# Filler products beside attention issued as four 128x32 column tiles

## The chip, the cores and the metric

One Trainium2 chip, all 8 of its cores. Every core runs the same program on its own 4 of 32 sequences; nothing passes between cores. The metric is device microseconds (us) of the slowest core, and lower is better.

## The reference

One sandwich transformer layer on x of 32 x 2048 x 1024, float32 (16 heads of 64, hidden size 3072, weights of the second half given as integers):

```python
def attn(x):                       # per sequence
    q, k, v = x@Wq+bq, x@Wk+bk, x@Wv+bv        # 16 heads of 64
    p = softmax(q @ k.T / sqrt(64))
    return (p @ v) @ Wo + bo
def ffn(x):                        # w_* are int * 1/127
    return (silu(x @ w_gate.T) * (x @ w_up.T)) @ w_down.T
x = x + layernorm(attn(layernorm(x)))
x = x + layernorm(ffn(layernorm(x)))
```

## The kernel before

A core's 4 sequences are 16 blocks of 512 tokens. All products are bf16 with 512 moving columns and fp32 sums in PSUM, which has 8 banks of 128 x 512.

The order of each engine's work is written out by hand by one Python program: `q.pe`, `q.dve`, `q.act`, `q.pool` and `q.dma` append an instruction to that engine's list, with the semaphore values that it waits for. Nothing is reordered later, so the order of the calls is the order of TensorE.

A short prologue makes keys and values of the first sequence. Then comes the attention loop: for each block 64 steps, 1,024 in all. A step treats two key tiles of one pair of heads and puts this on TensorE, in this order:

- `qk_step(i+1)` (L841): the scores of the step after, 4 products with 64 rows of contraction each, in two pairs. A pair works side by side on the two halves of the rows: tiling 64 x 128. ScalarE takes the exponential of each pair (L846) into `e_t`, and the next scores into the same bank wait for it.
- `pv_step(i)`: the values (L867), 8 products with 32 result columns each, four side by side on the four quarters of the columns: tiling 128 x 32, two groups of four. Then the softmax denominators (L877), 4 products of the same tiling, one group of four.
- two gaps. In each a chunk of other work may stand, the *filler*: 8 products of tiling 128 x 128 that add up into one bank. Fillers are the projections to K and Q (`kq_chunk`, L476) and V (`v_chunk`, L516) of a later block, and of earlier blocks the output projection (`o_chunk`, L652), gate and up (`gu_chunk`, L696) and down (`d_chunks`, L784, thirds of 24 products). Fillers use banks 6 and 7 in turn (`next_bank`); attention uses banks 0 to 5.

A chunk can also be 8 transposes of 128 x 128 (`transpose_chunk`, L429). `lay` deals the chunks out to 128 gaps per block. By the lists there are 720 chunks of gate and up (15 blocks of 48), 336 of down (14 of 24), 120 of the output (15 of 8) and 304 of K, V and Q (12 blocks of 24 and 16 more), 1,480 chunks or 11,840 products in the loop.

Each product is a weight load and a matmul, two instructions on TensorE's list. Weights of the fillers come through a ring of 512 KB transfers on SyncE's queue (L248). After the loop a tail of some 200 us finishes the last two blocks.

Of the kernel before, what the change touches and what calls it, by code (L numbers as in the profile page):

```python
# [12 lines left out]
D = 1024  # L13
# [6 lines left out]
NHC = FF // 128  # L20
# [78 lines left out]
def build_program(nseq=NSEQ):  # L99
# [24 lines left out]
    wd_t = sb("wd_t", [128, NHC * D], BF16)  # L124
# [38 lines left out]
    q = Queues()  # L163
# [110 lines left out]


    bank_free = [[] for _ in range(8)]
    fill = {"banks": [6, 7], "i": 0}

    def next_bank():
        b = fill["banks"][fill["i"] % len(fill["banks"])]  # L280
# [141 lines left out]
    def transpose_chunk(get, dst, t4, fm_tok, on_scalar):  # L422
# [18 lines left out]
            fm_tok.append(te)  # L441
        return Chunk(go)


    s_kst = [q.sem("s_kst%d" % i) for i in range(4)]
    kst_n = {"n": 0}
# [20 lines left out]
    def kq_chunk(kind, blk, oc):  # L467
        key = (kind, blk, oc // 2)

        def go():  # L470
            b = next_bank()
            w = unit_ap(key)
            fm = ln1_fm[blk]
            for di in range(8):
                o0 = (oc % 2) * 1024 + di * 128
                tp = q.pe(lambda e, o0=o0, di=di: e.matmul(  # L476
                    bank(b), w[:, o0:o0 + 128], fm[:, di * 512:(di + 1) * 512],
                    start=(di == 0), stop=(di == 7)),
                    [unit_ready(key)] + ln1_tok[blk] + bank_free[b] if di == 0 else (),
                    sig=(di == 7))  # L480
            unit_done(key, tp)
            if kind == "q" and oc == 7:
                fm_free[id(fm)] = [tp]
                if 1 <= blk <= 3:
                    h_gate.append(tp)
            sl = kst_n["n"] % 4
            kst_n["n"] += 1
            dst = kst[:, sl * 512:(sl + 1) * 512]
            bias = (bkt if kind == "k" else bqt)[:, oc:oc + 1]
            need = [tp, kst_tok[sl], t_bk, t_bq]  # L490
            if blk <= 4 and oc % 2:
                te = q.dve(lambda e: e.tensor_scalar(dst, bank(b), bias, None, ALU.add), need)
            else:
                te = q.act(lambda e: e.activation(dst, bank(b), AF.Identity, bias=bias), need)
            bank_free[b] = [te]
            s, g = blk // 4, blk % 4
            if kind == "k":
                d = KD[s * NPAIR + oc][:, g * 512:(g + 1) * 512]
            else:
                d = QD[blk * NPAIR + oc]  # L500

            def store():
                kst_tok[sl] = q.dma(lambda e: e.dma_start(out=d, in_=dst), s_kst[sl], [te])
            defer(1, store)
        return Chunk(go, [key])

    def v_chunk(blk, n, t4):
        keys = [("v", blk, 2 * n), ("v", blk, 2 * n + 1)]

        def go():  # L510
            b = next_bank()
            fm = ln1_fm[blk]
            for di in range(8):
                w = unit_ap(keys[di // 4])
                d0 = (di % 4) * 512
                tp = q.pe(lambda e, w=w, d0=d0, di=di: e.matmul(  # L516
                    bank(b), fm[:, di * 512 + t4 * 128:di * 512 + (t4 + 1) * 128],
                    w[:, d0:d0 + 512], start=(di == 0), stop=(di == 7)),
                    [unit_ready(keys[0]), unit_ready(keys[1])] + ln1_tok[blk] + bank_free[b]
                    if di == 0 else (), sig=(di == 7))  # L520
            unit_done(keys[0], tp)
            unit_done(keys[1], tp)
            sl = vst_n["n"] % 3
            vst_n["n"] += 1
            dst = vst[:, sl * 512:(sl + 1) * 512]
            te = q.dve(lambda e: e.tensor_tensor(  # L526
                dst, bank(b), bvb[:, n * 512:(n + 1) * 512], ALU.add),
                [tp, vst_tok[sl], t_bv[0]])
            bank_free[b] = [te]
            s, kt = blk // 4, 4 * (blk % 4) + t4  # L530
            p0 = s * NPAIR + 4 * n
            d = VD[p0:p0 + 4, :, kt * 128:(kt + 1) * 128].rearrange("j p c -> p j c")

            def store():
                vst_tok[sl] = q.dma(lambda e: e.dma_start(
                    out=d, in_=dst.rearrange("p (j c) -> p j c", c=128)), s_vst[sl], [te])
            defer(1, store)
        return Chunk(go, keys)
# [102 lines left out]
    def o_chunk(blk, t4, n):  # L641
        keys = [("o", blk, 2 * n), ("o", blk, 2 * n + 1)]

        def go():
            if t4 == 0 and n == 0:
                for task in norm_tasks[blk]:
                    ensure(task)
            b = next_bank()
            for di in range(8):
                w = unit_ap(keys[di // 4])  # L650
                d0 = (di % 4) * 512
                tp = q.pe(lambda e, w=w, d0=d0, di=di: e.matmul(  # L652
                    bank(b), attn_t[:, di * 512 + t4 * 128:di * 512 + (t4 + 1) * 128],
                    w[:, d0:d0 + 512], start=(di == 0), stop=(di == 7)),
                    [unit_ready(keys[0]), unit_ready(keys[1])] + attn_tok[blk] + bank_free[b]
                    if di == 0 else (), sig=(di == 7))
            unit_done(keys[0], tp)
            unit_done(keys[1], tp)
            if t4 == 3 and n == 1:
                attn_free[:] = [tp]  # L660
                o_done.add(blk)
            who = ("o", blk, t4)
            if n == 0:
                of_take(who)
            dst = of_ap(who)[:, n * 512:(n + 1) * 512]
            te = q.dve(lambda e: e.tensor_tensor(dst, bank(b), bob[:, n * 512:(n + 1) * 512],
                                                 ALU.add), [tp, t_bv[1], of_free[of_slot[who]]])
            bank_free[b] = [te]
            o_tok.setdefault((blk, t4), []).append(te)
            if n == 1:  # L670
                lno_tasks[(blk, t4)] = start_task(lno_task(blk, t4))
                of_task[of_slot[who]] = lno_tasks[(blk, t4)]
        return Chunk(go, keys)
# [14 lines left out]
    def gu_chunk(blk, hc, which):  # L688
        key = ("g", blk, hc)

        def go():
            b = next_bank()
            w = unit_ap(key)
            for di in range(8):
                o0 = which * 1024 + di * 128
                tp = q.pe(lambda e, o0=o0, di=di: e.matmul(  # L696
                    bank(b), w[:, o0:o0 + 128], ln3_t[:, di * 512:(di + 1) * 512],
                    start=(di == 0), stop=(di == 7)),
                    [unit_ready(key)] + ln3_tok[blk] + bank_free[b] if di == 0 else (),
                    sig=(di == 7))  # L700
            unit_done(key, tp)
            sl = hc % 2
            th = th_t[:, sl * 512:(sl + 1) * 512]
            if which == 0:
                tt = q.act(lambda e: e.activation(th, bank(b), AF.Tanh, scale=0.5 * QSC),  # L705
                           [tp, th_free[sl]])
                pump(1)
                t1 = q.dve(lambda e: e.scalar_tensor_tensor(  # L708
                    th, th, 1.0, bank(b), ALU.add, ALU.mult), [tt])
                bank_free[b] = [t1]  # L710
                gate["t1"] = t1
            else:
                dst = h_t[:, hc * 512:(hc + 1) * 512]
                te = q.dve(lambda e: e.scalar_tensor_tensor(  # L714
                    dst, th, 0.5 * QSC * QSC, bank(b), ALU.mult, ALU.mult),
                    [tp, gate["t1"]] + h_gate + h_free)
                th_free[sl] = te
                bank_free[b] = [te]
                h_tok[blk] = te
                if hc == NHC - 1:  # L720
                    fm_free[id(ln3_t)] = [tp]
        return Chunk(go, [key])
# [42 lines left out]
    def d_chunks(blk, t4):  # L765
        state = {}

        def piece(n, third):
            def go():
# [11 lines left out]
                            s_xf[sl], [xf_free[sl], x1_stored[(blk, t4)]])  # L781
                b = state["b"]
                for hc in range(8 * third, 8 * third + 8):
                    tp = q.pe(lambda e, hc=hc: e.matmul(  # L784
                        bank(b), h_t[:, hc * 512 + t4 * 128:hc * 512 + (t4 + 1) * 128],
                        wd_t[:, hc * D + n * 512:hc * D + (n + 1) * 512],
                        start=(hc == 0), stop=(hc == NHC - 1)),
                        [h_tok[blk]] + [cast_tok[("d", i)] for i in range(12)] + bank_free[b]
                        if hc == 0 else (), sig=(hc == NHC - 1))
                if third == 2:  # L790
# [282 lines left out]
    s_tok[1] = bank_free[2] + bank_free[3]  # L1073


    qk_step(0)
    for b in range(nblk):
        place = phases[b]
# [26 lines left out]


    fill["banks"] = [6, 7, 0, 1, 2, 3]
    for j in range(2):
        bank_free[2 * j] = list(s_tok[j])
        bank_free[2 * j + 1] = list(s_tok[j])  # L1110
# [62 lines left out]
```

How the kernel before makes its waits and increments, by code:

```python
            def body(eng):  # L73
                held = {}
                for fn, toks, sem, amt in steps:
                    for s, v in toks:
                        if held.get(s.name, 0) < v:
                            eng.wait_ge(s.handle, v)
                            held[s.name] = v
                    inst = fn(eng)
                    if sem is not None:
                        inst.then_inc(sem.handle, amt)
```

## Time and profile before

| | |
|---|---|
| median of 3 runs | 4784.07 us (4781.3 to 5096.04) |
| profiled execution | 4784.27 us, span of its slowest core (6) 4782.7 us |
| spans of the 8 cores | 4759.9 to 4782.7 us |
| TensorE busy | 4462.7 us (93%) |
| ScalarE busy | 2610.5 us (55%) |
| VectorE busy | 2104.5 us (44%) |
| mean granted TensorE clock, by core | 0.981 to 0.983 of full |

All rows are of core 6 of the profiled execution, in us from the first instruction. The span is 1.6 us short of the execution's own time; what lies around it is taken as fixed. A matmul row gives the start of the first of a run, the time to the modelled end of the last (which lies past the start of what follows) and the count, so distances between starts are read, not lengths. A weight load has rows of its own (PEld) and overlaps matmuls.

### The profile page before, as it was taken

The page shows a single profiled execution, that of the slowest core. Times are in us where ns is not written, and L with a number is a line of the kernel's source. Part 1 is how long each engine was busy: PE and PEld are TensorE (multiplying, and loading weights), DVE is VectorE, ACT ScalarE, POOL GpSimd, SP SyncE. Part 2 cuts the span into 40 slices and gives each one's busy share as a digit, 9 for nine tenths or more (in the row PEclk, how much of TensorE's full clock was granted, in tenths as well). Part 3 has the DMA queues.
Part 4 walks back from the last instruction along what each step waited for, and adds up shares of the span by engine and source line. Part 5 has one row for each costly group of instructions (what it writes and reads, how often), then busy time and mean ns, then how long its engine had stood idle before and what let it go on. Part 6 is the DMA issues. An engine that isn't in the chain of part 4 may idle for free.

```text
span 4782.7 us, 83991 instructions; the slowest of 8 cores (4759.9 to 4782.7 us)
## 1 busy us (share of the span) xinstructions
PE 4462.7 (93%) x30720; PEld 1661.7 (35%) x30720; DVE 2104.5 (44%) x3115; ACT 2610.5 (55%) x3097; POOL 349.6 (7%) x828
## 2 busy tenths in 40 slices
PE   6887899999999999999999999999999999999999
PEld 3322233333333333333333333333333333333334
DVE  3334345453453534435344453444535454545453
ACT  1365655556565565655556555565555656565621
POOL 1001001010010100101000010000101010101010
PEclk9998999999999999999999999999999999999999
DMA  7478844444454353544435444453443343434332
GB/s 170 125 163 200 199 147 154 159 147 154 134 174 150 133 175 123 179 145 146 163 122 191 140 147 156 145 164 132 154 159 140 127 147 125 150 123 151 121 126 103
DMA packets 296400, 712.77 MB, mean 149 GB/s; under 512 B 93568, under 2 KB 142720, under 8 KB 295552
## 3 DMA queue, kind: packets, MB, share of 16 engines
q1 hardware_dynamic: 291360, 679.59, 42.8%
q0 software_dynamic: 4640, 27.79, 3.8%
q8 instruction: 257, 4.21, 0.4%
q14 instruction: 143, 1.17, 0.1%
HBM read 611.33 MB, written 138.41 MB: 157 GB/s over the span
## 4 chain that ended last, share of the span: by engine, by line
PE 82%; DMA 6%; DVE 5%; ACT 4%; issue 3%; SPq 1%; POOL 0%; DVEq 0%; ACTq 0%; POOLq 0%
PE ps L696 27%; PE ps L784 13%; PE ps L841 10%; PE ps L867 10%; PE ps L476 8%; PE ps L652 5%; PE ps L516 4%; PE ps L877 4%; DMA xin<-x 3%; ACT e_t L846 3%; DMA xr<-x 1%; DVE bst L343 1%; DVE bst L344 1%; DVE th_t L708 1%; DMA v_d<-vst 1%
## 5 line engine op out<-in xcount | busy, mean ns | idle before, releaser
L846 ACT ACTIVATE e_t<-ps 128x1024 bf16<-128x1024 f32 x2048 | 1974.8, 1023 | 1038.8 <-PE ps L841 1038.8
L696 PE MATMUL ps<-ln_t,ring 128*128 128x512 bf16 x6144 | 1442.7, 387 | 129.3 <-DVE th_t L708 107.6
L696 PEld LDWEIGHTS ps<-ln_t,ring 128*128 128x128 bf16 x6144 | 573.7, 99 | 960.4 <-issue 361.3
L784 PE MATMUL ps<-wd_t,h_t 128*128 128x512 bf16 x3072 | 703.3, 380 | 7.8 <-DVE h_t L714 6.5
L841 PE MATMUL ps<-kv_t 64*128 64x512 bf16 x4096 | 640.4, 384 | 62.8 <-ACT e_t L846 56.0
L867 PE MATMUL ps<-e_t,kv_t 128*32 128x512 bf16 x8192 | 633.9, 386 | 25.6 <-DVE on_t L897 25.6
L708 DVE SCALAR_TENSOR_TENSOR th_t<-th_t,ps 128x512 f32<-128x512 f32 x384 | 259.2, 675 | 797.4 <-ACT th_t L705 797.2
L705 ACT ACTIVATE th_t<-ps 128x512 f32<-128x512 f32 x384 | 229.3, 597 | 457.1 <-PE ps L696 454.8
L906 DVE RECIPROCAL dn_t<-dn_t 128x128 f32<-128x128 f32 x512 | 461.5, 927 | 6.6
L784 PEld LDWEIGHTS ps<-wd_t,h_t 128*128 128x128 bf16 x3072 | 283.0, 98 | 409.3 <-issue 97.4
L877 PE MATMUL ps<-e_t,ones 128*32 128x512 bf16 x4096 | 400.2, 380 | 1.4 <-DVE dn_t L898 1.4
L352 POOL TENSOR_SCALAR rs<-mv 128x1 f32<-128x1 f32 x256 | 68.1, 266 | 4072.2 <-DVE mv L345 4071.9
L714 DVE SCALAR_TENSOR_TENSOR h_t<-th_t,ps 128x512 bf16<-128x512 f32 x384 | 260.4, 678 | 224.1 <-PE ps L696 222.8
L476 PE MATMUL ps<-ln_t,ring 128*128 128x512 bf16 x1408 | 329.0, 380 | 0.2 <-DVE ln_t L439 0.2
L841 PEld LDWEIGHTS ps<-kv_t 64*128 64x128 bf16 x4096 | 128.1, 94 | 505.0 <-issue 500.1
L867 PEld LDWEIGHTS ps<-e_t,kv_t 128*32 128x32 bf16 x8192 | 124.4, 94 | 448.1 <-issue 448.1
L652 PE MATMUL ps<-ring,attn_t 128*128 128x512 bf16 x1024 | 239.8, 386 | 8.1 <-DVE attn_t L910 8.1
L897 DVE COPY on_t<-ps 128x512 f32<-128x512 f32 x128 | 88.3, 690 | 313.0 <-PE ps L877 313.0
L795 ACT ACTIVATE of_t<-ps 128x512 f32<-128x512 f32 x128 | 76.5, 597 | 267.0 <-PE ps L784 256.5
L343 DVE BATCH_NORM_STATS2 bst<-of_t 128x6 f32<-128x512 f32 x128 | 87.2, 681 | 269.7 <-ACT of_t L795 269.4
L476 PEld LDWEIGHTS ps<-ln_t,ring 128*128 128x128 bf16 x1408 | 126.4, 98 | 188.2 <-issue 56.2
L526 DVE TENSOR_TENSOR vst<-ps,bvb 128x512 bf16<-128x512 f32 x128 | 87.3, 684 | 234.6 <-PE ps L516 191.6
(63 smaller groups left out, 2514.5 us busy)
## 6 DMA issues: line engine op xcount, KB each, us to landing
ring<-wgu_bf SPq DMA_DIRECT2D x384, 512.0 KB, 3.7
kv_t<-k_d SPq DMA_DIRECT2D x128, 512.0 KB, 4.1
kv_t<-v_d SPq DMA_DIRECT2D x128, 512.0 KB, 6.0
xr<-x SPq DMA_DIRECT2D x70, 512.0 KB, 6.5
ring<-wo_bf SPq DMA_DIRECT2D x64, 512.0 KB, 3.3
x_d<-xr SPq DMA_DIRECT2D x64, 512.0 KB, 4.2
xf<-x_d SPq DMA_DIRECT2D x64, 512.0 KB, 5.3
out<-xf SPq DMA_DIRECT2D x64, 512.0 KB, 3.0
```

Of the source, the lines that this page charges most:

```text
L476: tp = q.pe(lambda e, o0=o0, di=di: e.matmul(bank(b), w[:, o0:o0 + 128], fm[:, di * 512:(di + 1) * 512], start=(di == 0), stop=(di == 7)), ...
L652: tp = q.pe(lambda e, w=w, d0=d0, di=di: e.matmul(bank(b), attn_t[:, di * 512 + t4 * 128:di * 512 + (t4 + 1) * 128], w[:, d0:d0 + 512], st ...
L696: tp = q.pe(lambda e, o0=o0, di=di: e.matmul(bank(b), w[:, o0:o0 + 128], ln3_t[:, di * 512:(di + 1) * 512], start=(di == 0), stop=(di == 7 ...
L705: tt = q.act(lambda e: e.activation(th, bank(b), AF.Tanh, scale=0.5 * QSC), [tp, th_free[sl]])
L708: t1 = q.dve(lambda e: e.scalar_tensor_tensor(th, th, 1.0, bank(b), ALU.add, ALU.mult), [tt])
L714: te = q.dve(lambda e: e.scalar_tensor_tensor(dst, th, 0.5 * QSC * QSC, bank(b), ALU.mult, ALU.mult), [tp, gate["t1"]] + h_gate + h_free)
L784: tp = q.pe(lambda e, hc=hc: e.matmul(bank(b), h_t[:, hc * 512 + t4 * 128:hc * 512 + (t4 + 1) * 128], wd_t[:, hc * D + n * 512:hc * D + (n ...
L841: tp = q.pe(lambda e, lo=lo, hi=hi, kt=kt, j=j, hd=hd: e.matmul(bank(2 * j + hd), kv_t[lo:hi, base + kt * 128:base + (kt + 1) * 128], kv_t ...
L846: te = q.act(lambda e, j=j, sl=sl: e.activation(e_t[:, sl * 1024:(sl + 1) * 1024], ps[:, 1024 * j:1024 * (j + 1)], AF.Exp, scale=0.125), [ ...
L867: q.pe(lambda e, hd=hd, sl=sl, kt=kt, va=va, p0=p0: e.matmul(ps[p0:p0 + 32, 2048:2560], kv_t[:, va:va + 32], e_t[:, sl * 1024 + hd * 512:s ...
L877: tp = q.pe(lambda e, hd=hd, sl=sl, p0=p0: e.matmul(ps[p0:p0 + 32, 2560:3072], ones, e_t[:, sl * 1024 + hd * 512:sl * 1024 + (hd + 1) * 51 ...
L906: t = q.dve(lambda e, d=d: e.reciprocal(d, d), [to, tb])
```

## The change

A helper `mm` takes the place of `q.pe(... e.matmul(bank(b), ...))` in the five kinds of filler. While `fill["tiled"]` is set, that is from the first scores of the attention loop to its end, each product of 128 x 128 weights becomes four products of 128 x 32 weights, one per quarter of the result's columns (partitions 32c to 32c+31 of the same bank), with the same 512 moving columns. The wait stands before the first of the four, the signal behind the last. Transposes, prologue and tail keep full products, and the order of all work stays.

```diff
-    fill = {"banks": [6, 7], "i": 0}
+    fill = {"banks": [6, 7], "i": 0, "tiled": False}
...
+    def mm(b, lhs, rhs, first, end, after=(), sig=False):
+
+        if not fill["tiled"]:
+            return q.pe(lambda e: e.matmul(bank(b), lhs, rhs, start=first, stop=end), after, sig)
+        for c in range(4):
+            tp = q.pe(lambda e, c=c: e.matmul(
+                ps[32 * c:32 * c + 32, 512 * b:512 * (b + 1)], lhs[:, 32 * c:32 * c + 32], rhs,
+                start=first, stop=end), after if c == 0 else (), sig and c == 3)
+        return tp
...
-                tp = q.pe(lambda e, o0=o0, di=di: e.matmul(
-                    bank(b), w[:, o0:o0 + 128], fm[:, di * 512:(di + 1) * 512],
-                    start=(di == 0), stop=(di == 7)),
+                tp = mm(b, w[:, o0:o0 + 128], fm[:, di * 512:(di + 1) * 512], di == 0, di == 7,
                     [unit_ready(key)] + ln1_tok[blk] + bank_free[b] if di == 0 else (),
                     sig=(di == 7))
...
+    fill["tiled"] = True
     qk_step(0)
...
     fill["banks"] = [6, 7, 0, 1, 2, 3]
+    fill["tiled"] = False
```

The other four kinds of filler (`v_chunk`, `o_chunk`, `gu_chunk`, `d_chunks`) are rewritten in the same way.

## Rows read from the trace of the kernel before

**Rows 1.** The page, busy time, share of the span and instructions of each engine.
```profile
PE 4462.7 (93%) x30720; PEld 1661.7 (35%) x30720; DVE 2104.5 (44%) x3115; ACT 2610.5 (55%) x3097; POOL 349.6 (7%) x828
```

**Rows 2.** Attention loop's stretch: length, busy PE PEld DVE ACT POOL, clock, DMA.
```profile
200.10:4572.00 4371.90, 4119.96 (x29075) 1504.26 (x29076) 1931.89 (x2843) 2551.16 (x3014) 299.81 (x711) 0.98 0.47 151
```

**Rows 3.** Waits of PE in that stretch: us in total, times, longest.
```profile
PE ps L696 <- DVE th_t L708: 107.6, 40, 7.6
PE ps L841 <- ACT e_t L846: 56.0, 119, 0.9
```

**Rows 4.** Timeline of PE, a step with two filler chunks: start, length, what.
```profile
1178.08 0.60 PE L841 MATMUL ps<-kv_t 64*128 64x512 bf16 x4
1178.62 0.62 PE L867 MATMUL ps<-e_t,kv_t 128*32 128x512 bf16 x8
1179.06 0.39 PE L877 MATMUL ps<-e_t,ones 128*32 128x512 bf16 x4
1179.38 3.63 PE L696 MATMUL ps<-ln_t,ring 128*128 128x512 bf16 x16
1182.94 0.61 PE L841 MATMUL ps<-kv_t 64*128 64x512 bf16 x4
```

**Rows 5.** Timeline of PE, a step with one chunk, then one with transposes.
```profile
794.61 0.61 PE L841 MATMUL ps<-kv_t 64*128 64x512 bf16 x4
...
795.91 1.90 PE L476 MATMUL ps<-ln_t,ring 128*128 128x512 bf16 x8
797.75 0.61 PE L841 MATMUL ps<-kv_t 64*128 64x512 bf16 x4
...
799.05 0.62 PE L429 MATMUL ps<-ident,lnb 128*128 128x128 bf16 x8
799.50 1.89 PE L476 MATMUL ps<-ln_t,ring 128*128 128x512 bf16 x8
```

**Rows 6.** Timeline of PE, denominators and fillers behind them: the first, the last.
```profile
223.45 0.39 PE L877 MATMUL ps<-e_t,ones 128*32 128x512 bf16 x4
223.77 1.90 PE L476 MATMUL ps<-ln_t,wd_t 128*128 128x512 bf16 x8
...
4565.30 0.39 PE L877 MATMUL ps<-e_t,ones 128*32 128x512 bf16 x4
4565.62 1.90 PE L696 MATMUL ps<-ln_t,ring 128*128 128x512 bf16 x8
```

**Rows 7.** Timeline of PE, a filler that a wait holds, with the waits.
```profile
1164.61 0.39 PE L877 MATMUL ps<-e_t,ones 128*32 128x512 bf16 x4
1168.32 0.58 PE L696 MATMUL ps<-ln_t,ring 128*128 128x512 bf16 x1 [3.32 <-DVE th_t L708]
```

**Rows 8.** Timeline of PE, transposes between fillers.
```profile
1200.56 0.61 PE L429 MATMUL ps<-ident,lnb 128*128 128x128 bf16 x8
1203.72 1.89 PE L696 MATMUL ps<-ln_t,ring 128*128 128x512 bf16 x8 [2.56 <-DVE th_t L708]
1205.45 0.61 PE L429 MATMUL ps<-ident,lnb 128*128 128x128 bf16 x8
```

**Rows 9.** Timeline of the weight loads in the step of Rows 5.
```profile
795.15 0.12 PEld L867 LDWEIGHTS ps<-e_t,kv_t 128*32 128x32 bf16 x8 [0.42 <-issue]
795.38 0.11 PEld L877 LDWEIGHTS ps<-e_t,ones 128*32 128x32 bf16 x4
```

**Rows 10.** Timeline of ACT, the two exponentials of the step of Rows 5.
```profile
795.42 1.93 ACT L846 ACTIVATE e_t<-ps 128x1024 bf16<-128x1024 f32 x2
```

**Rows 11.** The page, the DMA queue of TensorE's instructions: packets, MB, share.
```profile
q8 instruction: 257, 4.21, 0.4%
```

**Rows 12.** A stretch at half clock (columns as Rows 2), and PE in it.
```profile
200.50:204.50 4.00, 3.04 (x20) 0.70 (x18) 0.13 (x1) 3.68 (x4) 0.00 (x0) 0.50 0.30 98
...
203.44 1.05 PE L867 MATMUL ps<-e_t,kv_t 128*32 128x512 bf16 x8
204.27 0.65 PE L877 MATMUL ps<-e_t,ones 128*32 128x512 bf16 x4
```

More of the change, by code:

```diff
@@ L515, in go @@
                 d0 = (di % 4) * 512
-                tp = q.pe(lambda e, w=w, d0=d0, di=di: e.matmul(
-                    bank(b), fm[:, di * 512 + t4 * 128:di * 512 + (t4 + 1) * 128],
-                    w[:, d0:d0 + 512], start=(di == 0), stop=(di == 7)),
+                tp = mm(b, fm[:, di * 512 + t4 * 128:di * 512 + (t4 + 1) * 128],
+                    w[:, d0:d0 + 512], di == 0, di == 7,
                     [unit_ready(keys[0]), unit_ready(keys[1])] + ln1_tok[blk] + bank_free[b]
@@ L651, in go @@
                 d0 = (di % 4) * 512
-                tp = q.pe(lambda e, w=w, d0=d0, di=di: e.matmul(
-                    bank(b), attn_t[:, di * 512 + t4 * 128:di * 512 + (t4 + 1) * 128],
-                    w[:, d0:d0 + 512], start=(di == 0), stop=(di == 7)),
+                tp = mm(b, attn_t[:, di * 512 + t4 * 128:di * 512 + (t4 + 1) * 128],
+                    w[:, d0:d0 + 512], di == 0, di == 7,
                     [unit_ready(keys[0]), unit_ready(keys[1])] + attn_tok[blk] + bank_free[b]
@@ L695, in go @@
                 o0 = which * 1024 + di * 128
-                tp = q.pe(lambda e, o0=o0, di=di: e.matmul(
-                    bank(b), w[:, o0:o0 + 128], ln3_t[:, di * 512:(di + 1) * 512],
-                    start=(di == 0), stop=(di == 7)),
+                tp = mm(b, w[:, o0:o0 + 128], ln3_t[:, di * 512:(di + 1) * 512], di == 0, di == 7,
                     [unit_ready(key)] + ln3_tok[blk] + bank_free[b] if di == 0 else (),
@@ L783, in go @@
                 for hc in range(8 * third, 8 * third + 8):
[L784 to L787, printed above, removed]
+                    tp = mm(b, h_t[:, hc * 512 + t4 * 128:hc * 512 + (t4 + 1) * 128],
+                        wd_t[:, hc * D + n * 512:hc * D + (n + 1) * 512], hc == 0, hc == NHC - 1,
                         [h_tok[blk]] + [cast_tok[("d", i)] for i in range(12)] + bank_free[b]
```

## The prediction

> **What bounds the kernel now.** I read the page's engine shares first, then the attention loop as one stretch, the waits in it, and single steps in PE's timeline. TensorE is busy 93% of the span, ScalarE 55%, VectorE 44% [rows 1]. The loop takes 4,372 of 4,783 us at a granted clock of 0.98 [rows 2], so TensorE runs at the upper of its levels (2.4 GHz) nearly throughout. Its longest waits in the loop are 107.6 us behind VectorE in 40 places and 56.0 us behind the exponentials in 119 [rows 3]: a few per cent of 4,372. TensorE's own issue sets the time, and what an ordinary step costs there is what counts.
>
> The step with two chunks lasts 1182.94 - 1178.08 = 4.86 us [rows 4], the one with a single chunk 797.75 - 794.61 = 3.14 us [rows 5]. Eight more products cost 1.72 us, so a product costs 0.216. In the longer step 16 products take 3.56 us up to the next scores, and 16 x 0.216 = 3.46 of that is pace: 0.10 is left. The two pairs of scores take 0.54 up to the values, 0.11 over their pace. The two groups of values take 0.44 up to the denominators [rows 4], or 0.22 a group: nothing is left over. The one group of denominators takes 0.32 up to the filler, 0.10 over. So there are three pauses of about 0.105 us in a step, just where the tiling changes (64x128, 128x32, 128x128), and none where only the operands do (values to denominators, transposes to filler: 8 transposes in 0.45 us, the filler right behind, rows 5).
>
> **The change, part by part.**
>
> *The pause between denominators and filler goes.* Both are then 128x32. Walking through PE's timeline step by step up to the last scores, 918 steps have a filler straight behind the denominators; the first and the last are in [rows 6], each with 0.32 from start to start. In 39 of the 918 the filler starts later than 0.33, held by another wait, as at 1164.61, where VectorE frees the bank 3.7 us on [rows 7]. There the pause lies under the wait and its removal gives nothing. The pauses from filler to scores and from scores to values stay, since 128x32 to 64x128 is a change as well. So 879 x 0.105 = 92.3 us less.
>
> *Transposes now change the tiling.* They stay 128x128. Behind the denominators (65 steps) and ahead of scores they pay what they paid before. Between fillers they pay newly. In the walk, 43 runs of transposes stand right behind a filler and 39 right before one. In 10 of the 43 and 26 of the 39 a bank wait is there already (1200.56 to 1203.72, of which 0.45 is the transposes' own work), which covers a pause; the second transpose of that stretch comes 1.73 = 8 x 0.216 behind its filler and has no cover [rows 8]. That leaves 33 + 13 = 46 new pauses: + 46 x 0.105 = 4.8 us.
>
> *A product becomes four.* The loop has 1,480 chunks or 11,840 products. Each was one load and one matmul and becomes four and four, 71,040 instructions more. What does a group of four cost against the 0.216 of a product? The nearest row is the values: 0.22 a group at a reading of 0.01 us, so the same to some 4 ns [rows 4]. Their weights hide as well: the four loads of the denominators start at 795.38, while the second group of values has yet to run, and take 0.11 [rows 9]. I take 0.216, an added cost of nothing; the cover is the preceding group, and each load takes less than one group. The bound above is no cover at all, 0.11 us on each group, or 1,302 us. The bound below is the same 0.216: a group streams the same 512 columns, and I see nothing to make it faster.
>
> Against this stands a rule of the Trainium skill, "TensorE: Matmul & The Clock Gate", Part 3, Measured speedup vs the span model: three column tiles with 512 moving columns ran only 2.38 times as fast as one behind the other. By it three tiles cost 3 / 2.38 = 1.26 products; a group of four at that price would take 0.272 us, and the sum would come to about 5,365 us. The 0.44 us for two groups of four does not agree, and that group is far closer to this kernel's use, so the rule gets a small chance below.
>
> *What comes next on the path.* The shorter step needs its exponentials sooner. With two chunks they have over two microseconds to spare. In the tightest ordinary step, with one chunk and a K evacuation on ScalarE, they end at 795.42 + 1.93 = 797.35 and the next scores start at 797.75 [rows 5, 10]: 0.40 in hand, of which the change takes 0.105. So ScalarE doesn't become the bound there. Waits that a transfer or VectorE ends a fixed time after TensorE set it off get longer by what the steps between have shrunk. I put that at 0.1 us for some 60 of them (the 40 of [rows 3] among them), 6 us, between 0 and 12 (two steps each). The order of work is unchanged: a group's wait stands ahead of its first tile as it stood ahead of the product, and the queues of SyncE and GpSimd keep their order.
>
> *Sum.* 92.3 - 4.8 - 6 = 81.5 us. The profiled execution took 4784.27 us, so 4784.3 - 81.5 = 4,702.8; the median of the runs is 4784.07, the same. I say 4,702, or 1.7% less. Differences up to 2% are about what a measurement of this kernel can't tell from no change; the line of 2% is at 4,688, a gain of 96 us, which the sum misses by 14. This case's own range is 4,683 to 4,735. The upper end is a group 3 ns dearer than 0.216 (11,840 x 0.003 = 36 us). The lower end takes the pause at 0.11 in all 918 places (101 us) with no wait lengthened and no new pause. The sum falls below 4,688 if most of these go right together.
>
> **The rivals.**
>
> *Instructions come too late (slower).* TensorE's instructions came in 257 packets of 4.21 MB together [rows 11]. 30,720 loads and as many matmuls [rows 1] make 239 in a packet. With 71,040 more there are 297 more packets. In a run of fillers a packet now lasts 239 / 8 = 30 groups or 6.5 us instead of 26. A packet's transfer takes 0.4% x 16 engines x 4782.7 / 257 = 1.2 us on average. If TensorE stood still for each added packet, it would cost 297 x 1.2 = 356 us: 4,702 + 356 = 5,058. It turns into a loss from 82 / 297 = 0.28 us a packet. Against it: in the walk the ordinary steps of either length agree to a few ns, though every fourth takes up a new packet, so the next one is fetched ahead of need, and 6.5 us is five times the transfer. For it: no row shows eight instructions per 0.216 us for longer than the three groups of values and denominators. Chance 0.08.
>
> *A long run of column tiles is slower than a short one.* The place is each group beyond the third. The loads may be early only because the array had been idle for the pause before. The gain is gone at 82 / 11,840 = 7 ns a group; it is 2% slower at 15 ns, and with the loads' 0.11 [rows 9] wholly bare the time is 4,702 + 1,302 = 6,004. Against it: denominators, the third group, come as promptly as the second. Chance 0.05, nearer the lower prices. The skill's 2.38 above is this rival with a price of 0.056 a group.
>
> *The clock falls.* In a stretch of the lower level (1.2 GHz, clock 0.50), after TensorE had stood waiting, two groups of values take 204.27 - 203.44 = 0.83 us, or 0.415 each [rows 12]. If column tiles alone couldn't hold the clock up, 11,840 groups would cost 0.2 us more each, 2,368 us: 7,070. Against it: the column tiles in the loop run at 0.98 so far, though always among full products. Chance 0.03.
>
> *It doesn't do what it says.* The pause might belong to the change from attention's operands to the fillers', and stay. Then only the new pauses count: 4,784 + 5 = 4,789. Against it: no pause between values and denominators, nor between transposes and filler, where operands change too. Chance 0.04.
>
> **How the numbers follow.** The first case has 0.80: 0.13 of it beyond 2% (below 4,688), 0.67 within. The fourth rival, 0.04, is within 2%. The other three, 0.16, are slower by more than 2%. So faster 0.13, same 0.71, slower 0.16. The range runs from 4,676, below the first case's lower end, to 4,790, which takes in the rival at 4,789. The slower rivals stay outside it.
>
> **What would show it.** Right: in PE's timeline denominators to the first filler group 0.22 instead of 0.32; groups of four 0.216 apart; steps of 4.75 and 3.03 us; filler to scores still about 0.32 from the last group; transposes behind fillers a tenth later; the loop near 4,290 us. Wrong: groups further apart than 0.22 (third rival's place if evenly, instructions if now and then, clock if the granted clock falls), or 0.32 still standing behind the denominators. The forecast also falls if exponentials begin to hold the scores in ordinary steps, so that the 119 waits of [rows 3] become several hundred.

## The result, and the profile after

The changed kernel takes 4726.83 us in the median of its four runs (4717.8 to 5202.31); the profiled execution took 4728.11 us, with a span of 4726.6 us on core 2. Its ratio to the kernel before is 0.9873, interval 0.9851 to 0.9894: about 61 us of 4784 gained, clear of no change and under 2%. Runs in which a whole die was granted a lower clock (5202.31 is one; there are such runs of the kernel before too) are left out of all ratios and medians below, and where only one or two others remain, their times stand without a ratio. The forecast was 4,702, a gain of 82: the direction and the range held, and a quarter of the forecast gain is missing.

PE's timeline of the changed kernel, one step with one chunk and one with two (start, length, what; the answer to [rows 4, 5]):

```profile
1725.52 0.61 PE L843 MATMUL ps<-kv_t 64*128 64x512 bf16 x4
1726.06 0.62 PE L869 MATMUL ps<-e_t,kv_t 128*32 128x512 bf16 x8
1726.50 0.39 PE L879 MATMUL ps<-e_t,ones 128*32 128x512 bf16 x4
1726.71 1.90 PE L449 MATMUL ps<-ln_t,ring 128*32 128x512 bf16 x32
1728.55 0.61 PE L843 MATMUL ps<-kv_t 64*128 64x512 bf16 x4
...
1733.30 0.61 PE L843 MATMUL ps<-kv_t 64*128 64x512 bf16 x4
1733.84 0.62 PE L869 MATMUL ps<-e_t,kv_t 128*32 128x512 bf16 x8
1734.28 0.39 PE L879 MATMUL ps<-e_t,ones 128*32 128x512 bf16 x4
1734.49 3.63 PE L449 MATMUL ps<-ln_t,ring 128*32 128x512 bf16 x64
1738.05 0.39 PE L843 MATMUL ps<-kv_t 64*128 64x512 bf16 x2
```

Denominators to filler is 0.21, where it was 0.32. The steps last 3.03 and 4.75 us instead of 3.13 and 4.86, and the filler's 64 products (16 groups of four) take 3.56 up to the next scores, as the 16 full products did. The ordinary step is what the prediction said, to 0.01 us.

So the missing part lies in steps that aren't ordinary. The waits of PE in the loop of the changed kernel (us in total, times, longest; the answer to [rows 3]):

```profile
PE ps L449 <- DVE th_t L712: 112.4, 40, 8.3
PE ps L843 <- ACT e_t L848: 53.6, 109, 2.7
PE ps L869 <- DVE on_t L899: 30.8, 16, 11.0
```

The largest is 5 us longer than before (107.6), in as many places. One core's list is too coarse for the rest, so I walked through PE's starts of both traces, from the first scores to the last, and put each distance between two neighbouring groups into one of three kinds: up to 0.13 us over the pace of 0.216 (0.056 for transposes) is *pause*; more, by less than 0.33, with the granted clock at half, is *half clock*; all else is *wait*. The sums below are what lies over the pace, as a mean over cores 0, 1, 3, 5, 6 and 7 (cores 2 and 4 lack matmul records in the trace of before and are left out throughout):

| us in the loop | before | after | difference |
|---|---|---|---|
| pauses | 315 | 225 | -90 |
| waits | 294 | 312 | +17 |
| half clock | 47 | 57 | +10 |
| length of the loop | 4361 | 4300 | -61 |

(Rounding leaves 2 us.) 90 us of pauses went, and 28 came back as waits and half clock. Step by step, against what each step's changes of tiling should have given, the 28 stand in few places: in blocks 2 to 11 together, step 41 +5.2, step 16 +5.1, step 47 +3.4, step 0 +2.8 and step 63 +2.5, that is 19 of 28.

Step 41 of one block (the scores at 1746.17 before and 1738.05 after start it) with the load that VectorE waits for, in the timelines of SyncE's queue (SPq), VectorE (DVE) and PE, before and then after:

```profile
1736.45 0.61 PE L841 MATMUL ps<-kv_t 64*128 64x512 bf16 x4
...
1740.18 0.41 SPq L392 DMA_DIRECT2D xin<-x  x1
...
1746.17 0.61 PE L841 MATMUL ps<-kv_t 64*128 64x512 bf16 x4
...
1746.99 0.69 DVE L343 BATCH_NORM_STATS2 bst<-xin 128x6 f32<-128x512 f32 x1 [5.77 <-DMA xin<-x]
...
1750.91 1.45 PE L696 MATMUL ps<-ln_t,ring 128*128 128x512 bf16 x4 [3.37 <-DVE th_t L708]
```

```profile
1732.22 0.37 SPq L392 DMA_DIRECT2D xin<-x  x1
...
1738.05 0.61 PE L843 MATMUL ps<-kv_t 64*128 64x512 bf16 x4
...
1740.56 0.69 DVE L343 BATCH_NORM_STATS2 bst<-xin 128x6 f32<-128x512 f32 x1 [7.24 <-DMA xin<-x]
...
1743.70 0.63 DVE L712 SCALAR_TENSOR_TENSOR th_t<-th_t,ps 128x512 f32<-128x512 f32 x1
...
1744.48 5.96 PE L449 MATMUL ps<-ln_t,ring 128*32 128x512 bf16 x64 [5.06 <-DVE th_t L712]
```

VectorE stands before the load of `xin` for the norm of a later block. Behind it in VectorE's list waits the operation that frees the filler's bank, and TensorE waits for that bank. Single blocks scatter (3.37 and 5.06 us here, on two cores); in the mean over blocks 2 to 10 step 41 grew from 10.50 to 10.97 us while the ordinary step fell by 0.107. The load is issued in step 39 (scores at 1736.45 before, at 1728.55 after), less than two steps ahead of step 41. In the mean over the same blocks it is issued 3.74 us into that step before and 4.08 after, takes some 7 us in both (7.03 and 6.93), and lands 1.05 us into step 41 before and 1.50 after. Of these 0.45 us, 0.21 are the two shortened steps between; the other 0.24 is that it lands later counted from step 39 as well. Step 16 of one block after the change:

```profile
3088.67 1.28 DVE L756 SCALAR_TENSOR_TENSOR xf<-of_t,rs,xf 128x1024 f32<-128x1024 f32 x1 [1.60 <-POOL rs L752]
3089.87 0.68 DVE L899 COPY on_t<-ps 128x512 f32<-128x512 f32 x1
...
3090.70 1.04 PE L869 MATMUL ps<-e_t,kv_t 128*32 128x512 bf16 x8 [2.29 <-DVE on_t L899]
```

Here VectorE waits for GpSimd's part of a norm, and the copy that frees the value bank stands behind that. In the mean over blocks 2 to 10 VectorE's list of norm work that ends in this copy starts 21.66 us ahead of step 16 before the change and 21.00 after. In between it goes at its own pace: the idle time ahead of each operation is the same in both to 0.1 us, but for one place ahead of step 16 where 0.20 us of slack before is gone after. So five shortened steps and part of a sixth pass while it runs (0.53 us and more), and the copy, which started 0.60 us into step 16, now starts at 0.94.

Busy time and clock in step 41 and step 47 after the change, and then in step 47 before it (stretch, length, busy PE PEld DVE ACT POOL, clock, DMA):

```profile
1738.05:1750.36 12.31, 7.25 (x84) 2.82 (x80) 7.30 (x11) 2.54 (x3) 0.74 (x2) 0.72 0.30 118
1774.13:1784.20 10.07, 7.52 (x102) 3.35 (x98) 4.59 (x7) 4.63 (x6) 0.00 (x0) 0.83 0.52 171
```

```profile
1780.40:1788.90 8.50, 5.95 (x49) 2.82 (x48) 4.49 (x7) 4.63 (x6) 0.00 (x0) 1.00 0.58 200
```

In step 47 a filler behind transposes waits for its bank; the wait is as long as before (2.55 against the 2.56 of [rows 8]). In this block the granted clock then fell to 1.2 GHz and the next groups ran at half pace: 10.07 us instead of the 8.60 that this step takes where the clock stays, at a mean clock of 0.83. Before, the clock stayed at 1.00 in this block. The time at half clock in the loop grew from 140 to 177 us (mean of eight cores). Most of that lies in step 47, in step 63 and in step 0 behind it: together from 19 to 40 us in blocks 2 to 11 (mean of the six cores). Step 41 has 40 us of it in both.

### The profile page after: what moved, and what is told of

It is laid out like the page before. It is cut to its first block, busy times and chain, and to the rows that moved or that the text cites. A ratio compares the mean times of both kernels' runs of the same rounds, so it can differ in the third digit from the quotient of the medians.

```text
span 4726.6 us, 154998 instructions; the slowest of 8 cores (4705.5 to 4726.6 us)
## 1 busy us (share of the span) xinstructions
PE 4395.0 (93%) x66207; PEld 1862.8 (39%) x66240; DVE 2102.6 (44%) x3115; ACT 2610.5 (55%) x3097; POOL 348.4 (7%) x828
## 4 chain that ended last, share of the span: by engine, by line
PE 80%; DMA 8%; DVE 5%; ACT 3%; issue 3%; SPq 1%; POOL 0%; DVEq 0%; ACTq 0%; POOLq 0%
PE ps L449 49%; PE ps L843 10%; PE ps L869 10%; PE ps L447 6%; PE ps L879 4%; DMA xin<-x 4%; ACT e_t L848 2%; DMA q_d<-kst 1%; DMA v_d<-vst 1%; DMA xr<-x 1%; DVE bst L343 1%; DMA k_d<-kst 1%; DVE th_t L712 1%; DVE bst L344 1%; DVE dn_t L908 1%
## 5 line engine op out<-in xcount | busy, mean ns | idle before, releaser
L449 PE MATMUL ps<-ln_t,ring 128*32 128x512 bf16 x28672 | 1702.5, 388 | 133.6 <-DVE th_t L712 112.4
L449 PEld LDWEIGHTS ps<-ln_t,ring 128*32 128x32 bf16 x28672 | 786.2, 99 | 939.3 <-issue 203.2
L449 PE MATMUL ps<-wd_t,h_t 128*32 128x512 bf16 x10752 | 621.0, 379 | 7.1 <-DVE h_t L718 5.9
L449 PEld LDWEIGHTS ps<-wd_t,h_t 128*32 128x32 bf16 x10752 | 291.1, 97 | 297.7 <-issue 12.5
L449 PE MATMUL ps<-ring,attn_t 128*32 128x512 bf16 x3840 | 223.0, 382 | 5.6 <-DVE attn_t L912 3.9
L900 DVE TENSOR_TENSOR dn_t<-ps,ds_t 128x512 f32<-128x512 f32 x128 | 88.3, 690 | 177.2 <-ACT ds_t L898 177.2
L449 PE MATMUL ps<-ring,ln_t 128*32 128x512 bf16 x2816 | 162.0, 379 | 0.0
```

Of the source, the lines that this page charges most:

```text
L449: tp = q.pe(lambda e, c=c: e.matmul(ps[32 * c:32 * c + 32, 512 * b:512 * (b + 1)], lhs[:, 32 * c:32 * c + 32], rhs, start=first, stop=end) ...
L900: tb = q.dve(lambda e: e.tensor_tensor(dn_t, bank(5), ds_t, ALU.add), [ta])
```

## The experiments

The theory: the pause belongs to the change of tiling and goes as costed; what comes back sits in waits whose end is set by work that was set off steps earlier, and in the half clock behind such waits. The rivals: the pause belongs to full 128-column products and not to the change; column tiles or the instructions for them cost by themselves and lengthen the transfers.

### Two tiles of 64 columns: a third tiling stays

```diff
-        for c in range(4):
+        for c in range(2):
...
-                ps[32 * c:32 * c + 32, 512 * b:512 * (b + 1)], lhs[:, 32 * c:32 * c + 32], rhs,
-                start=first, stop=end), after if c == 0 else (), sig and c == 3)
+                ps[64 * c:64 * c + 64, 512 * b:512 * (b + 1)], lhs[:, 64 * c:64 * c + 64], rhs,
+                start=first, stop=end), after if c == 0 else (), sig and c == 1)
```

> The changed kernel, but each filler product is two tiles of 64 columns instead of four of 32: a step has three tilings again (64x128, 128x32, 128x64), and TensorE gets 11,840 x 2 = 23,680 instructions more than before. If the pause belongs to the change of tiling, ordinary steps take 4.86 and 3.13 us as before, the new pauses beside transposes stay, and the time is that of before plus about 5 us: ratio 1.00 to 1.005. If the pause belonged to full 128-column products beside narrow ones, the steps would take 4.75 and 3.03 and the time would be that of the changed kernel, ratio 0.987. If the instructions that TensorE fetches lengthen the waits, the waits of the loop grow here too, by a third of the 28 us seen in the changed kernel, with ordinary steps at 4.86: ratio 1.003 to 1.006; if only shorter steps lengthen them, the waits stay within a few us of before.

Measured: ratio to before 1.0043 (1.0013 to 1.0073), median 4796.1 us. PE's timeline of this kernel, a step with two chunks:

```profile
1753.21 0.60 PE L843 MATMUL ps<-kv_t 64*128 64x512 bf16 x4
1753.74 0.61 PE L869 MATMUL ps<-e_t,kv_t 128*32 128x512 bf16 x8
1754.18 0.39 PE L879 MATMUL ps<-e_t,ones 128*32 128x512 bf16 x4
1754.51 3.64 PE L449 MATMUL ps<-ln_t,ring 128*64 128x512 bf16 x32
1758.08 0.39 PE L843 MATMUL ps<-kv_t 64*128 64x512 bf16 x2
```

0.33 stands between denominators and filler again, and the step takes 4.87 (by the walk 4.873, 13 ns more than with full products). So 128x32 to 128x64 costs a pause too, though both are column tiles. Waits and half clock come to 336 us by the walk (before 341), with twice the filler's instructions: no growth.

### Only the second gap tiled: one change more

```diff
+                    fill["tiled"] = part == 1
                     c.go()
```

> The changed kernel, but only fillers of a step's second gap are tiled in four; those of the first gap are full products. By the lists of chunks the loop then has 3,422 changes of tiling, against 3,033 before and 2,195 in the changed kernel. At 0.107 us a change: steps with two chunks 4.97 us (one change more than before), steps with a single chunk in the second gap 3.03 and in the first 3.13, and 389 x 0.107 = 42 us over the kernel before: ratio 1.008. If what the changed kernel gains came from narrow products as such, this one would gain about half as much: ratio 0.994. If the added instructions cost by themselves, ratio above 1.010 with ordinary steps above 4.97.

One run counts, with 4812.88 us, about 0.6% over the kernel before; 0.8% was expected. The profiled execution is another one, so only steps in which the granted clock was full are read from it. PE's timeline of this kernel, two steps with two chunks each:

```profile
1751.43 0.61 PE L843 MATMUL ps<-kv_t 64*128 64x512 bf16 x4
...
1756.40 0.61 PE L843 MATMUL ps<-kv_t 64*128 64x512 bf16 x4
...
1757.38 0.39 PE L879 MATMUL ps<-e_t,ones 128*32 128x512 bf16 x4
1757.70 1.90 PE L447 MATMUL ps<-ln_t,ring 128*128 128x512 bf16 x8
1759.53 1.91 PE L449 MATMUL ps<-ln_t,ring 128*32 128x512 bf16 x32
1761.38 0.39 PE L843 MATMUL ps<-kv_t 64*128 64x512 bf16 x2
```

They last 4.97 and 4.98 us, with a fourth change between the full and the tiled product (1.83 = 8 x 0.216 + 0.10). By the walk, steps with a single full chunk take 3.133 and steps with a single tiled one 3.027. Two, three or four changes give 4.75, 4.86 and 4.97: the price goes by the count of changes alone.

### The pause put back, all added instructions kept

```diff
     def qk_step(i):
         P = i // 8
         base = (P % 2) * KVW
+        q.pe(lambda e: e.matmul(ps[:, 0:32], kv_t[:, base:base + 128],
+                                kv_t[:, base + 2048:base + 2080], start=True, stop=True),
+             [kv_tok[P]] + s_tok[0])
```

> The changed kernel with one small full product (128x128 weights, 32 moving columns, its result never read) ahead of each step's scores. All the column tiles and all 71,040 added instructions stay, but a third tiling is back in each step, at 0.107 us for the change and some 0.03 us for the product: ordinary steps of about 4.89 and 3.16 us, a little longer than before. If the 28 us given back came from shorter steps, the waits of the loop (waits and half clock together, 341 us before and 369 in the changed kernel by the same count) fall back to 330 to 345 us. If they came from fetching more than twice the instructions, or from column tiles in any other way, they stay at 365 to 375. Ratio to before 1.006 to 1.010 in the first case, 1.012 to 1.016 in the second.

Measured: ratio to before 1.006 (1.0043 to 1.0077), median 4809.58 us, steps of 4.875 and 3.148 us. Waits and half clock come to 320 us: 275 and 45. That is below the changed kernel's 369, below before's 341 and below the 330 to 345 expected; some 10 of it is the small product filling time in which the scores waited for exponentials. The added instructions are all still there, so their fetching is not what lengthened the waits, nor are column tiles as such. The length of the step is: with it back, the load of step 41 lands 0.95 us into that step (1.05 before, 1.50 in the changed kernel) and the copy of step 16 starts 0.38 us into it (0.60 and 0.94).

### The transposes moved: first ahead of a gate chunk

Steps 47, 55 and 63 held the four transposes of a later block's norm, between gate and up or behind them. With two filler banks in turn, the chunk behind such transposes needs the bank of the chunk just ahead of them.

```diff
-            lay(t1_list(nt1), 88, ngap)
+            for g, c in zip((94, 102, 110, 126), t1_list(nt1)):
+                place.setdefault(g, []).insert(0, c)
```

The same edit in the changed kernel and in the kernel before:

> The changed kernel, but the four transposes of the norm ahead of each block's projections stand ahead of a gate chunk (gaps 94, 102, 110, 126) instead of behind gate or up chunks. In the two traces the steps 47, 55 and 63 of blocks 1 to 10 take some 8 us more than their products need, because the chunk behind the transposes waits for its bank, and TensorE falls to half clock there in most blocks of the changed kernel. If those waits come from the order gate, transposes, up with two banks in turn, they go: about 11 x 8 = 85 us less than the changed kernel, ratio to before 0.969, and half-clock time in the loop falls from 176 us to under 120. If the waits come from VectorE's queue and not from the bank order, they only move: ratio 0.985 to 0.99.

> The kernel before with the same move of the transposes. If the bank order makes the waits: some 75 to 85 us less than before, ratio 0.983. The tiling then gains 0.107 x (changes removed) on top in e3, less what shorter steps give back: with the steps 47 and 63 out of the way the given-back part should be about 20 us instead of 28, so e3 is 65 to 70 us below e4. If the given-back part had nothing to do with these waits, e3 is 60 us below e4; if fetching instructions made it, the same 60.

Measured: ratios to before of 0.9833 (0.9811 to 0.9854) and 0.9946 (0.9926 to 0.9965). Both miss: 19 us below the changed kernel where 85 were expected, 26 below the kernel before where 75 to 85 were. The time at half clock is 154 us, not under 120. The two differ by 54 us, where 65 to 70 or 60 were expected; with these intervals that decides nothing. The timeline of step 47 of the changed kernel with this move shows where the wait went:

```profile
1757.72 0.62 PE L429 MATMUL ps<-ident,lnb 128*128 128x128 bf16 x8
...
1758.87 0.59 ACT L896 ACTIVATE ds_t<-ps 64x512 f32<-64x512 f32 x1
1759.49 0.59 ACT L898 ACTIVATE ds_t<-ps 64x512 f32<-64x512 f32 x1
1760.11 1.02 ACT L437 ACTIVATE ln_t<-ps 128x1024 bf16<-128x1024 bf16 x1
...
1761.27 1.91 PE L449 MATMUL ps<-ln_t,ring 128*32 128x512 bf16 x32 [1.09 <-ACT ln_t L437]
```

The up chunk now waits for the transposes' bank, because ScalarE evicts it behind two copies of the denominators, which it makes only in steps that end a pair of heads (47, 55, 63, and not 51, which ran without a wait). The order of banks was half of it; the place in the pair was the other half.

### The transposes in other steps, and the load's wait moved away

Gaps 90, 100, 106 and 118 in place of those four lie in steps 45, 50, 53 and 59, none of which ends a pair. The second move lets VectorE come to the loaded rows later:

```diff
+        if blk >= 5 and t4 >= 2:
+            t0 = clock["t"]
+            while clock["t"] < t0 + 8:
+                yield 0
         sl, xs = xin_place(n)
```

> The changed kernel with the same four transposes ahead of a gate chunk again, but at gaps 90, 100, 106 and 118, so in steps that don't end a pair of heads. In the run with gaps 94, 102, 110, 126 the up chunk behind gate and transposes still waited 1.3 us in steps 47, 55 and 63 and not in step 51: those three end a pair, and ScalarE copies the denominators ahead of the transposes' eviction. If that order on ScalarE and before it the bank order made the waits, steps with transposes take 5.42 us everywhere, the stretch of steps 47 to 63 loses some 8 us per block, and the time is some 80 us below the changed kernel: ratio to before 0.970. If VectorE's queue makes them wherever they stand: 0.983 as in the run before.

Measured: ratio to before 0.9725 (0.9706 to 0.9744), median 4650.1 us. Steps with such transposes take 5.42 throughout.

> The kernel before with that move, and with the statistics of the norm's third and fourth row tile issued eight gaps later, when their load has landed: in step 41 VectorE stood before that load and held back the filler's bank (step 41 takes 10.5 us where 4.86 are needed). If both waits go: 77 + 60 us, ratio 0.971. If the load's wait only moves to a later step: ratio 0.984.

> The kernel before with both moves once more (transposes at gaps 90, 100, 106, 118, later statistics), for an undisturbed profile and an interval. Ratio 0.970 by the one undisturbed run so far (4638.5 us), so the tiling on top of both moves is worth 0.956 / 0.970, about 67 us, of 87 by the count of changes. If shorter steps give it back, waits and half clock together are some 15 to 20 us lower here than the 209 us of the changed kernel with both moves, at named steps (0, 16, 48, 50, 56), and the ordinary steps are 4.86 and 3.13.

Measured: 4638.5 us in the one run of the first that counts; ratio to before 0.9705 (0.9688 to 0.9721) in the second.

> The changed kernel with both moves. Against the run of the kernel before with both moves it has 814 changes of tiling less, at 0.107 us 87 us. If the part given back (28 us) sat in the waits of the steps 41, 47, 49 and 63 and the half clock behind them, at most 12 us are given back here (steps 0 and 16, where VectorE waits for GpSimd's chain of the norm), so the difference is 75 to 85 us: ratio to before 0.954 to 0.956. If fetching more than twice the instructions delays the transfers, the difference stays 60 us: 0.959.

Measured: ratio to before 0.9561 (0.9542 to 0.958), median 4571.93 us: the fastest of all, and 3.2% below the changed kernel (0.9561 / 0.9873). PE's longest waits in its loop (us in total, times, longest):

```profile
PE ps L847 <- ACT e_t L852: 58.0, 115, 4.6
PE ps L873 <- DVE on_t L903: 22.8, 12, 10.5
PE ps L453 <- DVE h_t L722: 21.4, 23, 1.5
```

The 112 us behind `th_t` are gone. By the walk, in the same kinds of sums as above:

| us in the loop | before, both moves | after, both moves | difference |
|---|---|---|---|
| pauses | 314 | 232 | -82 |
| waits | 184 | 193 | +9 |
| half clock | 19 | 15 | -3 |
| length of the loop | 4221 | 4147 | -75 |

With the waits of steps 41 to 63 out of the way, 6 us come back instead of 28 (15 to 20 were expected of this pair, 12 at most before that), and the tiling is worth 75 us of loop instead of 61. By run times it is (0.9705 - 0.9561) x 4784 = 69 us, less than the 75 to 85 that I had expected. The intervals of the run times allow either, and the rival's 60 too; what speaks against 60 is the loop's 75, from one profile of each kernel.

### The transposes tiled as well

```diff
-                tp = q.pe(lambda e, o=o, i=i: e.transpose(o, i, ident),
-                          [tin, t_id] + bank_free[b] if c == 0 else (), sig=(c == 7))
+                for k in range(4 if fill["tiled"] else 1):
+                    p0, p1 = (32 * k, 32 * k + 32) if fill["tiled"] else (0, 128)
+                    tp = q.pe(lambda e, o=o[p0:p1, :], i=i[:, p0:p1]: e.transpose(o, i, ident),
+                              [tin, t_id] + bank_free[b] if c == 0 and k == 0 else (),
+                              sig=(c == 7 and p1 == 128))
```

> The changed kernel with both moves, and the transposes of the loop too as four column tiles each (32 stationary columns by 128 moving), so that no step has a third tiling: 168 changes less than without, 18 us. If a group of four transposes keeps the 0.056 us of one full transpose: 15 to 18 us below the run without it. If eight instructions can't be issued in 0.056 us, 8 x 0.05 us more per chunk on 108 chunks, 43 us, and it is some 25 us above.

Measured: 4570.19 and 4575.82 us in the two runs that count, against a median of 4571.93, and a loop of 4147 us in both kernels: no gain. PE's timeline of step 45, first without and then with tiled transposes:

```profile
1689.89 0.39 PE L883 MATMUL ps<-e_t,ones 128*32 128x512 bf16 x4
1690.21 0.62 PE L433 MATMUL ps<-ident,lnb 128*128 128x128 bf16 x8
1690.76 3.64 PE L453 MATMUL ps<-ln_t,ring 128*32 128x512 bf16 x64
1694.33 0.39 PE L847 MATMUL ps<-kv_t 64*128 64x512 bf16 x2
```

```profile
1691.88 0.39 PE L886 MATMUL ps<-e_t,ones 128*32 128x512 bf16 x4
1692.10 0.62 PE L435 MATMUL ps<-ident,lnb 128*32 128x128 bf16 x32
1692.55 3.76 PE L456 MATMUL ps<-ln_t,ring 128*32 128x512 bf16 x64
1696.24 0.61 PE L850 MATMUL ps<-kv_t 64*128 64x512 bf16 x4
```

Both pauses go (0.32 to 0.22 ahead of the transposes, 0.55 to 0.45 behind), and the 32 tiled transposes keep the 0.45 us of the eight full ones. But the fillers then take 3.69 up to the scores, where they took 3.57: between the two chunks stands one distance of 0.34, and it ends 0.11 after TensorE's semaphore event for ScalarE at 1694.29, the eviction of the transposes. TensorE came 0.21 us earlier and waited 0.12 of it. Waits and half clock in the loop grew from 209 to 223 us, about as much as the 13 us of pauses that went. Where a wait ends last, a pause taken away ahead of it is worth nothing.

## Why the prediction was right, and where it fell short

- *Where the pauses are and what they cost: right.* 0.107 each (0.12 with tiles of 64 columns), at every change of tiling and nowhere else; 128x64 tiles and the kernel with four changes show it, the kernel with the pause put back as well. The rival that the pause might belong to the fillers' operands falls.
- *The sum of the pauses: right.* 92.3 - 4.8 = 87.5 was forecast, 90 us went.
- *A group of four costs what a product does: right,* 0.216 for runs of 16 groups. The rival of slower long runs falls, and with it, in this use, the price that the prediction estimated from the 2.38 of the Trainium skill ("TensorE: Matmul & The Clock Gate", Part 3, Measured speedup vs the span model): 0.272 us by that estimate, 0.216 measured.
- *Instructions too late: this rival falls.* TensorE's instructions now came in 534 packets where [rows 11] has 257 (297 more were forecast, 277 came), and no ordinary step got longer:

```profile
q8 instruction: 534, 8.75, 0.8%
```

- *The clock: this rival falls too,* since ordinary steps of column tiles take 4.75 us, groups 0.216 apart, and the loop's granted clock is 0.98 as it was. But the clock did take a share, 10 us of half pace behind waits, that the sum had no term for.
- *The step that failed is the last term of the sum, the lengthened waits.* I put it at 6 us, between 0 and 12, as 0.1 us for each of some 60 waits: one shortened step each, two at most. It measured 17 us of waits, and 28 with the half clock that follows them, for which the sum had nothing. At step 41 and at step 16 it was 0.5 us per block, half clock included. At step 16 the allowance of one or two steps failed: the work that ends the wait was set off more than five shortened steps earlier. At step 41 two shortened steps explain 0.21; the load also lands 0.24 later counted from step 39, because its issue stands 0.34 later in SyncE's queue. That the length of the step makes both is shown by the kernel with the pause put back, where they are gone; why SyncE comes to the load later stays open.
- *The range held in part by luck.* Its room above 4,702 was for a group 3 ns dearer, which did not come; the waits filled it instead.
- *Open:* why the clock fell more often behind the same wait of 2.55 us at steps 47 and 63. That it goes when the wait goes is shown (half-clock time in the loop 70 us with both moves, against 177; 71 in the kernel before with both).

## What to carry to other kernels

Count the changes of tiling per step in a timeline and price them from the starts on either side; a tile of another width is another tiling. A gain spread thinly over every step is not additive: a wait that ends on a chain of fixed length takes back the gain of all the steps that the chain spans (more than five at step 16 here, two at step 41), so find where each wait's chain began before putting a size on it. Those waits were worth more than the change itself: the two moves that took most of them away brought 0.9873 to 0.9561, 149 us, where the tiling had brought 61.

## What the runs showed that was not expected

Eight instructions (four loads and four matmuls of 32 columns) were issued every 0.056 us for eight groups in a row in the tiled transposes, so the filler's eight per 0.216 us are far from a limit of issue. And one wait of 2.55 us can cost more than half as much again: in step 47 the half clock behind it took 10.07 - 8.60 = 1.5 us.
